# Attention scores on four row groups at a time, with a new order of the slot

## The diff under test

Each `scores` call now computes a whole image: for each of the four combinations of `c` and `odd` four matmuls go to the four row groups, into a `bS` of four banks. To free the two banks, `bKT`, `bC` and `bV` are given up: turned queries and keys go through `bT`, and the attention product shares `bVC` with the values and the output product. The expansion of the query gates is taken out of `collapse` and done for both images by `expand_gates`, and ScalarE copies both in one operation. `odd_qT` has one buffer in place of two. TensorE and ScalarE have a new order in the slot. On VectorE the small operations of both norms stand ahead of the sums of squares, the second image is normalised at the start of the next slot, and routing and placing go between the gate operations, in some slots held back by one, and no longer between those of the inverse square roots.

```diff
-        odd_qT = sb("odd_qT", [P, PAIR, KC, N], F32)
+        odd_qT = sb("odd_qT", [P, KC, N], F32)
-        cg = sb("cg", [P, KC, N], F32)
+        cg = sb("cg", [P, PAIR, KC, N], F32)
-        bT, bQK0, bQK1, bV, bKT, bC = [pb(n) for n in ("bT", "bQK0", "bQK1", "bV", "bKT", "bC")]
-        bS = ctx.enter_context(nc.psum_tensor("bS", [P, 2, 512], F32))
+        bT, bQK0, bQK1, bVC = [pb(n) for n in ("bT", "bQK0", "bQK1", "bVC")]
+        bS = ctx.enter_context(nc.psum_tensor("bS", [P, 4, 512], F32))
...
-                def scores(pair, b, half):
+                def scores(pair, b):
...
-                    if late(n, 1) or half:
-                        pe.wait_ge(q["sig_ready"], 2 * n + half)
+                    if late(n, 1):
+                        pe.wait_ge(q["sig_ready"], 2 * n)
                     for c in range(KC):
                         for odd in range(2):
-                            for u in range(2):
-                                first = 2 * HD * (2 * half + u)
-                                rows = slice(first, first + HD * (1 + odd))
-                                mm = nc.tensor.matmul(bS[0:N, u, (2 * c + odd) * N:(2 * c + odd + 1) * N], qkT[rows, b, KC + c, :],
-                                                      (odd_qT if odd else qkT)[rows, b, c, :], start=True, stop=True)
+                            for g in range(4):
+                                rows = slice(2 * HD * g, 2 * HD * g + HD * (1 + odd))
+                                mm = nc.tensor.matmul(bS[0:N, g, (2 * c + odd) * N:(2 * c + odd + 1) * N], qkT[rows, b, KC + c, :],
+                                                      odd_qT[rows, c, :] if odd else qkT[rows, b, c, :], start=True, stop=True)
...
+                def expand_gates():
+                    pe.wait_ge(q["gate_q_ready"], a + 1)
+                    pe.wait_ge(q["x1T_lo"], min(s, SLOTS))
+                    pe.wait_ge(q["qkT_ready"], 2 * a + 2)
+                    for b in range(PAIR):
+                        for kc in range(KC):
+                            mm = nc.tensor.matmul(xT_ps[:, b, kc, :], gate_q[0:N, b].rearrange("n h d -> n (h d)")[:, kc * P:(kc + 1) * P],
+                                                  m.ident_f[0:N, 0:N], start=True, stop=True, skip_group_check=True)
+                    mm.then_inc(q["gates_done"], 1)
```

And the end of VectorE's slot:

```diff
-                if has_p:
-                    sum_squares(0)
                 st.settle()
                 if ok(0, SLOTS):
...
                     st.mark(v.tensor_scalar(squares[0:N, NR2:NCOLS], squares[0:N, NR2:NCOLS], LN_EPS, None, ALU.add))
                 if has_p:
+                    sum_squares(0)
+                if ok(1, SLOTS):
+                    dve.wait_ge(q["x1T_hi"], s)
+                    v.tensor_tensor(x1T[:, (s - 1) % 2, :, 1], xT_ps, x1T[:, (s - 1) % 2, :, 0], ALU.subtract).then_inc(q["x1T_lo"], 1)
+                if has_p:
                     sum_squares(1)
...
-                if s in choose_in:
-                    dve.wait_ge(q["lg_read"], sum(choose_in[s]))
-                    chains.append(route(*choose_in[s]))
-                if s in place_in:
-                    chains.append(place(*place_in[s]))
...
-                if has_a:
-                    chains.append(first_context())
                 st.settle()
                 in_turn(st, *chains)
...
+                if has_a:
+                    gate_collapse(a, 0)
                 if has_p:
-                    normalise(0)
+                    normalise(p, 0, now)
...
-                if has_p:
-                    normalise(1)
```

More of the change, by code:

```diff
@@ L632, in turn @@
                     pe.wait_ge(q["qn_ready"], n + 1)
-                    if late(n, 1):
+                    if b == 0:
+                        pe.wait_ge(q["x1T_lo"], min(s - 1, SLOTS))
+                        if ok(ROUTE + 1, SLOTS):
+                            pe.wait_ge(q["lg_read"], r)
+                    else:
                         pe.wait_ge(q["qkT_ready"], n)
@@ L657, in collapse @@
                     if b == 0:
-                        pe.wait_ge(q["gate_q_ready"], pair + 1)
-                    if late(n, 1):
-                        pe.wait_ge(q["c_ready"], n)
[L661 to L665, removed]
+                        pe.wait_ge(q["vgate_ready"], pair + 1)
+                        if has_p:
+                            pe.wait_ge(q["v_copied"], 2 * p + 2)
+                        elif has_o:
+                            pe.wait_ge(q["h2_ready"], o + 1)
+                    else:
+                        pe.wait_ge(q["c_ready"], n)
                     pe.wait_ge(q["sig_ready"], 2 * n + 2)
@@ L690, in project_v @@
                         pe.wait_ge(q["h2_ready"], o + 1)
-                    product(bV[0:N, 0:D + 2 * HEADS], p % 2, b, m.w_hi, m.w_lo, slice(2 * D, QKV)).then_inc(q["v_done"], 1)
+                    product(bVC[0:N, 0:D + 2 * HEADS], p % 2, b, m.w_hi, m.w_lo, slice(2 * D, QKV)).then_inc(q["v_done"], 1)
                 if has_a:
                     turn(0)
-                if has_p:
-                    project_qk(0)
-                if has_a:
[L698 to L703, removed]
+                if has_o:
+                    pe.wait_ge(q["v_copied"], 2 * min(p, SLOTS))
+                    pe.wait_ge(q["c_ready"], 2 * o + 2)
+                    nc.tensor.matmul(bVC[0:N, :], m.ones[:, 0:N], m.bias_rows[:, OUT_AT:BIASES].unsqueeze(1).to_broadcast([P, PAIR, D]), start=True, stop=False,
+                                     skip_group_check=True)
+                    for b in range(PAIR):
+                        mm = exact(bVC[0:N, b * D:(b + 1) * D], cT, b, m.w_out, slice(0, D), first=False)
+                    mm.then_inc(q["wo_done"], 1)
+                if has_a:
+                    scores(a, 0)
                 if s in place_in:
@@ L710, in slot @@
                     ranks(first, n)
[L711 to L721, removed]
-                if has_a:
-                    scores(a, 0, 1)
+                if has_a:
+                    turn(1)
+                if has_p:
+                    project_qk(0)
+                if ok(1, SLOTS):
+                    pe.wait_ge(q["x1_ready"], s)
+                    if has_a:
+                        pe.wait_ge(q["qkT_ready"], 2 * a + 2)
+                    elif late(s, 2):
+                        pe.wait_ge(q["x1T_lo"], s - 1)
+                    transposes(x1, q["x1T_done"])
                 if has_p:
                     project_qk(1)
+                    project_v(0)
                 if has_a:
-                    turn(1)
-                    collapse(a, 0)
-                    scores(a, 1, 0)
+                    scores(a, 1)
+                    expand_gates()
+                if has_p:
+                    project_v(1)
                 if has_r:
@@ L732, in slot @@
                     pe.wait_ge(q["x1T_lo"], min(s, SLOTS))
+                    if has_a:
+                        pe.wait_ge(q["cg_ready"], a + 1)
+                    elif late(r, 1):
+                        pe.wait_ge(q["lg_read"], r)
+                    transposes(rows_of_x2(r), q["x2T_done"])
+                if has_a:
+                    collapse(a, 0)
+                if has_r:
+                    pe.wait_ge(q["x2T_ready"], r + 1)
                     if late(r, 1):
                         pe.wait_ge(q["lg_read"], r)
-                    transposes(rows_of_x2(r), q["x2T_done"])
-                if has_p:
-                    project_v(0)
-                if has_a:
-                    scores(a, 1, 1)
-                if has_r:
-                    pe.wait_ge(q["x2T_ready"], r + 1)
                     for b in range(PAIR):
@@ L770, in keep_v, with keep_gates @@
                         act.wait_ge(q["vgate_ready"], p)
-                    nc.scalar.copy(vg[0:N, b], bV[0:N, 0:D + 2 * HEADS]).then_inc(q["v_copied"], 1)
+                    nc.scalar.copy(vg[0:N, b], bVC[0:N, 0:D + 2 * HEADS]).then_inc(q["v_copied"], 1)
                 def resonance(pair, b, half):
                     n = 2 * pair + b
-                    for u in range(2):
-                        act.wait_ge(q["score_done"], 4 * n + 2 * half + u + 1)
+                    act.wait_ge(q["score_done"], 4 * n + 4)
                     if late(n, 2) and half == 0:
                         act.wait_ge(q["col_done"], n - 1)
-                    nc.scalar.activation(sig[0:N, b, half].rearrange("n u j t -> n u (j t)"), bS[0:N, :, 0:4 * N], ACT.Sigmoid,
+                    nc.scalar.activation(sig[0:N, b, half].rearrange("n u j t -> n u (j t)"), bS[0:N, 2 * half:2 * half + 2, 0:4 * N], ACT.Sigmoid,
                                          bias=sig_bias[0:N, :], scale=SHARP).then_inc(q["sig_ready"], 1)
[L782 to L795, removed]
+                def keep_gates():
+                    act.wait_ge(q["gates_done"], a + 1)
+                    if late(a, 1):
+                        act.wait_ge(q["c_ready"], 2 * a)
```

(141 more changed lines are left out.)

69 lines of the change are left out of this document (18 added, 51 removed).

## What the kernel has to compute

```python
x_norm = (x - mu) / jnp.sqrt(var + LN_EPS) * ln_w + ln_b
q = _l2norm(split_heads(x_norm @ Wq))          # 16 heads of 16
k = _l2norm(split_heads(x_norm @ Wk))
v = split_heads(x @ Wv)
align = jnp.einsum('bhtd,bhsd->bhts', q, k)
resonance = jax.nn.sigmoid((align - THRESH) * SHARP)
gate_q = jnp.einsum('bhtd,d->bht', q, gq)
gate_k = jnp.einsum('bhsd,d->bhs', k, gk)
modulation = resonance * gate_q[..., :, None] * gate_k[..., None, :]
collapse = jnp.einsum('bhts,bhsd->bhtd', modulation, v)
h = x + collapse @ Wo + bo
logits = _layernorm(h) @ Wg                    # then top-2 routing and the experts
```

## Baseline

| | us |
|---|---|
| median of 3 runs (lowest to highest) | 1264.31 (1262.98 to 1264.96) |
| the profiled execution's own time | 1264.94 |
| its span in the profile | 1263.1 |
| TensorE matmul busy | 1167.5 (92%) |
| VectorE busy | 868.8 (69%) |
| ScalarE busy | 610.1 (48%) |

### Profiler output for the unedited kernel

One profiled execution on the slowest core, in us unless ns is written; L12 is line 12 of the kernel. 1 busy time (PEld: TensorE's weight loads), 2 busy tenths in 40 slices (PEclk: granted clock), 3 DMA queues, 4 the chain that ended last, 5 costly groups with the idle time before them and its releaser, 6 DMA issues.

```text
span 1263.1 us, 37912 instructions
## 1 busy us (share of the span) xinstructions
PE 1167.5 (92%) x12272; PEld 964.8 (76%) x12273; DVE 868.8 (69%) x2987; ACT 610.1 (48%) x1255; POOL 437.0 (35%) x354
## 2 busy tenths in 40 slices
PE   7479999999999999993399999999999999999886
PEld 5357777777777777772288888888888888888764
DVE  6768888888888888877355566665566665556553
ACT  4257777777777777751133333333333333333332
POOL 0000005050505050626344544454444454444332
PEclk9679999999999999995599999999999999999998
DMA  8312334333434333211123323323332323322221
GB/s 278 124 40 81 89 89 90 89 91 90 91 93 90 96 89 94 50 43 23 52 44 51 46 43 49 50 46 50 46 46 46 50 47 49 49 43 46 43 33 25
DMA packets 78793, 84.65 MB, mean 67 GB/s; under 512 B 25856, under 2 KB 68928, under 8 KB 78560
## 3 DMA queue, kind: packets, MB, share of 16 engines
q1 hardware_dynamic: 51856, 52.83, 15.4%
q0 software_dynamic: 25024, 28.79, 14.9%
q10 hardware_dynamic: 1808, 1.64, 0.4%
HBM read 52.76 MB, written 30.37 MB: 66 GB/s over the span
## 4 chain that ended last, share of the span: by engine, by line
PE 41%; issue 3%; DMA 3%; DVE 2%; POOL 1%; ACT 1%; POOLq 0%; ACTq 0%; DVEq 0%
PE bY L1258 21%; PE bH L1275 19%; PE bX L1242 2%; DMA out_rows<-y,to_id 2%; DMA x<-xln_rows,from_id 1%; DVE act_hi L1345 1%; DVE y L1357 1%; ACT act_f L1298 1%; DVE act_lo L1346 1%; POOL out_rows L1207 0%; POOL x L1216 0%; POOLq L1131 0%; DVE xT L1339 0%; ACTq L1298 0%; ACT xT L1292 0%
## 5 line engine op out<-in xcount | busy, mean ns | idle before, releaser
L1298 ACT ACTIVATE act_f<-bH,b 128x256 f32<-128x256 f32 (+1 forms) x472 | 190.5, 454 | 393.5 <-PE bH L1275 382.9
L1275 PE MATMUL bH<-xT,w_ffn_hi 128*128 128x256 bf16 (+1 forms) x1888 | 301.1, 266 | 6.2 <-issue 4.3
L885 POOL DMA_INDIRECT table_rows<-entry,slot_i x128 | 146.4, 1144 | 419.3 <-DVE entry L962 210.1
L1207 POOL DMA_INDIRECT out_rows<-y,to_id x109 | 180.5, 1656 | 291.6 <-DVE y L1357 124.9
L1275 PE MATMUL bH<-xT,w_ffn_lo 128*128 128x256 bf16 (+1 forms) x944 | 249.4, 266 | 0.0
L1258 PE MATMUL bY<-w_ffn_hi,act_hi 128*128 x872 | 238.7, 274 | 3.8 <-DVE act_lo L1346 2.6
L1258 PE MATMUL bY<-w_ffn_hi,act_lo 128*128 x872 | 238.3, 273 | 0.0
L1258 PE MATMUL bY<-w_ffn_lo,act_hi 128*128 x872 | 238.3, 273 | 0.0
L1345 DVE CAST act_hi<-act_f 128x512 bf16<-128x512 f32 (+1 forms) x236 | 95.4, 404 | 188.2 <-ACT act_f L1298 187.9
L1275 PEld LDWEIGHTS bH<-xT,w_ffn_hi 128*128 x1888 | 175.1, 98 | 34.4 <-issue 8.9
L1346 DVE TENSOR_TENSOR act_lo<-act_f,act_hi 128x512 bf16<-128x512 f32 (+1 forms) x236 | 153.8, 652 | 8.1
(11 more groups left out here) (212 smaller groups left out, 2000.9 us busy)
## 6 DMA issues: line engine op xcount, KB each, us to landing
w_stage<-in_w_ffn SPq DMA_DIRECT2D x32, 512.0 KB, 7.1
out_rows<-h SPq DMA_DIRECT2D x32, 204.0 KB
xln_rows<-x SPq DMA_DIRECT2D x32, 204.0 KB
h<-in_txt SPq DMA_DIRECT2D x32, 154.0 KB
h_again<-in_txt SPq DMA_DIRECT2D x32, 154.0 KB
pat<-in_patches SPq DMA_DIRECT2D x12, 384.0 KB, 5.4
table_rows<-entry,slot_i POOLq DMA_INDIRECT x128, 2.7
x<-xln_rows,from_id POOLq DMA_INDIRECT x109, 2.8
```

The costliest lines, as they stand in the source:

```text
L885: nc.gpsimd.indirect_dma_start(dram["table"], bass.IndirectOffsetOnAxis(ap=slot_i[0:N, b, i:i + 1], axis=0), entry[0:N, b, i, :], None).th ...
L1207: nc.gpsimd.indirect_dma_start(dram["out"], bass.IndirectOffsetOnAxis(ap=to_id[:, k % 2, h:h + 1], axis=0), y[:, k % 2, h], None, compute_ ...
L1275: mm = nc.tensor.matmul(bH[b][:, f * TILE:f * TILE + P * row_parts(u)], lhs, xT[:, at, p, kc, 0:P * row_parts(u)], start=i == 0, stop=i == ...
L1298: ins = nc.scalar.activation(act_f[:, 2 * b + f, cols], bH[b][:, f * TILE:f * TILE + P * row_parts(u)], ACT.Gelu, bias=m.b1[:, bass.ds(e * ...
```

## Measured

New time over old: 0.9904, so faster.

| | before | after |
|---|---|---|
| median of 4 runs, us | 1264.63 | 1252.7 (1249.04 to 1256.41) |
| the profiled execution's own time, us | 1264.94 | 1249.04 |
| its span, us | 1263.1 | 1247.2 |

The ratio is 0.9904, with a 95% interval from 0.988 to 0.9929: the kernel is faster by about 12 us, a third of the 35 us forecast. The profiled execution is the shortest of the four, so the spans differ by 15.9 us.

A forecast was written before the change was run, and what follows sets the result against it. TensorE was taken to bound the attention block, with VectorE close after the change. At 13.8 us a slot in place of 15.0, 29 full slots gain 35 us: about 1229 us, range 1208 to 1256 us.

The forecast's parts named there:

- The scores: Score matmuls on TensorE: with four row groups side by side, a whole image costs about 0.9 us, the slot 1.8 us less.
- The slot was mis-measured: Attention block: a slot takes 15.0 us, from VectorE's residual addition coming 8 times in 120 us.
- TensorE's floor: TensorE in a slot after the change: it would need 13.2 us, the 15.0 us slot less 1.8 us.
- VectorE's floor: VectorE in a slot: 13.0 us of operations plus some 0.7 us of its own gaps, about 13.7 us.
- the gain of 1.2 us: Each full slot of the attention block: 13.8 us in place of 15.0 us.
- the ring that the forecast named: Slot's end: second image's collapse, VectorE's product and output product follow each other, only a transposition between; no size given.
- one mean slot for all: Attention block: 13.8 us for each of 29 full slots, a gain of 35 us together.
- the late normalisation: Slot's start: queries normalised in the next slot let TensorE start earlier; no size given.
- the rival: TensorE: gaps from shared buffers and ring lower its clock to 0.85; 15.5 us a slot, about 1279 us; chance of slower 0.12.
- What bounded the kernel before: Attention block: TensorE is the bound, busy all the time at full clock from 300 to 400 us.

## Looking back

### Why the gain was a third of the forecast

The forecast was a gain of 35 us, to 1229 us. Measured were 1252.7 us after 1264.63, a gain of 12 us. The direction was right, and the time lies inside the range from 1208 to 1256 us, near its upper end.

**The scores: the term was right in size.** The forecast was that a whole image's scores would cost 0.9 us, and a slot 1.8 us less. Four half calls of 0.90 us became two calls of 0.91 us. With the matmuls issued for two row groups at a time, all else as changed, a call took 1.34 us. So of the 1.8 us a slot, 0.9 came from putting the two halves of an image into one call, and 0.9 from two more groups side by side. The Trainium skill says in TensorEngine Tiling (Array Packing), Key Properties, that different tiles can load weights and multiply in parallel. The trace agrees: four groups take 0.91 us where two take 1.34. The same section says that a change of the tiling mode drains the engine. The first step of a call takes 0.26 us where the two after it take 0.18, which is in keeping with that, but no run here separates a drain from other costs of starting a call.

**The slot was mis-measured.** The forecast took 15.0 us, from 8 additions in a stretch of 120 us. The starts in the trace are 15.45 us apart. TensorE's floor after the change was therefore about 13.65 us (15.45 less 1.8), not 13.2. The same reading of VectorE's rows gives it a floor of about 14.2 us and not 13.7, an estimate: 86.56% of 15.45 us, and 0.8 us of its own gaps. Both moved up alike, so the gain of 1.2 us was hardly touched by the mistake.

**Slots without routing came out as forecast.** They fell from 15.45 to 14.17 us, by 1.28 us where the forecast had 1.2. TensorE's floor would have allowed 1.8; the other 0.5 us are two gaps. The attention product waits 0.2 us until ScalarE has copied the values out of the bank that they now share, and the output product waits 0.3 us for VectorE's product behind the second collapse. The second is the ring that the forecast named. But the forecast took its 13.8 us from VectorE's floor of 13.7, and with two Newton rounds less on VectorE (some 1.6 us a slot) these slots stayed at 14.17 us. So VectorE's amount of work did not set their length, and that the gain came out so near is in part luck.

**The failed step is the use of one mean slot for all.** The forecast set VectorE's mean floor against TensorE's and took "13.8 us a slot, a gain of 1.2 us, and 29 full slots". But three of four slots in the middle carry routing (VectorE chooses the experts), ranks (TensorE counts rows) or placing (VectorE turns the counts into places). They took 14.9, 14.9 and 15.9 to 17.0 us, and four slots together fell from 62.3 to 60.0 or 61.0 us only. The twenty slots of the middle gained 8.4 us, where 1.2 us each would have been 24. This is the main cause of the missing gain, and most of it is in the slots with routing and placing: there TensorE waits for the first half of VectorE's slot, which ends with the low part of the transposed rows. The expansion of the gates goes into the same bank and must wait for that. Routing or placing and the late normalisation stand in that half. The waits there are 0.43 us with routing and 1.39 us with placing, and the slots with placing became longer than any slot without ranks was before (15.9 after 15.5). The slots with ranks have hardly any such wait: they pay about 0.4 us for the ranks on TensorE (14.53 us after 14.17 in the run of 1225.2 us, without a wait) and wait 0.21 us at the second collapse, and they gained 1.0 us.

The same shows from the other side. With the scores on two groups at a time, the three kinds of slot took 14.97, 15.40 and about 16.0 us, those with routing and ranks without a wait of TensorE. Four groups make TensorE faster by 0.86 us a slot, but the slots with routing came down by 0.06 us only, those with ranks by 0.46, and those with placing not at all.

That this is a matter of order, and only in a smaller part of VectorE's amount of work, was shown by three runs with the scores on four groups. With two Newton rounds taken out of VectorE's second half, the time fell to 1236.4 us, 5.5 us of that at the block's start, and the waits at the expansion stayed as they were. With a subtraction of 1.22 us then moved from the first half into the second, at the same amount of work, the time fell by 11 us more, to 1225.2 us: the wait in the routing slots vanished, that in the placing slots fell from 1.39 to 0.67 us in most of them. This move was tried only with the lighter VectorE. With the second image's normalisation (0.68 us) alone put back to the end of its slot, the changed kernel took 1240.65 us, 12 us less at its full amount of work (8.2 us between the profiled executions, about 3 of them the clock).

Room in the second half is short too: with routing and placing put back among the inverse square roots the kernel took 1261.8 us, and TensorE waited up to 1.84 us at the second collapse instead; its clock fell more often too, and the two were not separated.

**The late normalisation was judged the wrong way round.** The forecast said that it lets TensorE start its slot earlier. The run that undid it was faster: it had cost the first half 0.68 us, and saved 0.2 us of waiting at the output product, which did not shorten the slots without routing: they took 14.17 us with it and without it.

**The end of the block was not in the sum.** The last six slots lost 4.3 us. One of them went from 15.48 to 19.18 us: it has ranks and placing at once ahead of the expansion, and TensorE waited 3.23 us there. The last went from 13.12 to 15.48 us, with waits of 2.08 and 0.68 us for ScalarE. The other four became 1.8 us shorter together. With the subtraction moved as above, the first of these waits fell to 2.21 us and its slot to 16.78. The waits of the last slot were tested by no run.

**The clock: the rival was real but small.** The forecast's way to slower was gaps and a falling clock. In three of the five placing slots in the middle the granted clock fell after the wait of 1.39 us (to a mean of 0.89 over 16 us, between its two levels of 2.4 and 1.2 GHz, where it was 1.00 in the others), and such a slot took 1 us longer. That is 3 us in the profiled execution, not the 50 us between the 1229 and the 1279 us of the forecast. The three other executions took 3 to 7 us longer with a mean clock of 0.949 to 0.953 where this one has 0.955, so the clock may have cost more there; they have no trace. At the block's start it went the other way: from 75 to 90 us the granted clock was 0.97 after the change and 0.71 before.

**What bounded the kernel before was read rightly.** With one Newton round in the kernel before, its full slots kept their 15.45 us and TensorE stayed busy for all of 300 to 400 us. It gained 6.7 us (10.0 between the profiled executions, 5.6 of these ahead of the first output product, where slots are not full). It is only after the change that VectorE's order shows.

How the 12 us come about, in the profiled executions (15.9 us apart): 10.1 us between the first and the last output product (6.0 in five slots without routing, 8.4 in the twenty of the middle, 4.3 lost in the last six), and 5.8 us around them, where the earlier start counts. With two row groups at a time, the rest of the change kept, the time was 1265.09 us (ratio 1.0017, 0.9997 to 1.0037). So taking the four groups away takes all of the measured gain away. The rest of the change brings 6.9 us in the first 25 full slots (15.45 to 14.97 us without routing, where the joined calls alone save TensorE 0.9), and loses 8.6 us in the last six.

### What to carry to other kernels

When an engine that was busy all the time is made faster, its partners' mean load says little: ask for each kind of slot which operation of the partner it will wait for, and what stands ahead of that operation in the partner's order. Work that nobody waits for belongs behind the hand-over, and work moved to the start of the next slot stands ahead of one. Banks given up for more parallel matmuls are paid for with waits where two uses now share one bank.

### What the runs showed of the hardware

Putting two half calls of 8 matmuls on two row groups each into one call saved as much as spreading the 16 over four groups: 1.80 us (two calls), 1.34 (one call, two groups at a time) and 0.91 (four groups). A wait of 1.39 us in TensorE was followed by a lower granted clock three times in five with the changed kernel, and never in five placing slots of 15.6 us with one Newton round, so the same gap does not always cost the same.
